# A shared expert moved from a recurrent scan into the routing stage, and two scans written out

### What is the reference?

```python
# Layer 2, scan
next_h = tanh(prev_h @ Wh + xw)                      # 512 steps
# Layer 2, feed-forward
h = _layernorm(x, ln_g, ln_b).reshape(Tn, D)
logits = h @ Wr
top_vals, top_idx = jax.lax.top_k(logits, 2)         # gates, positions, capacity 732 an expert
routed = ...                                         # 7 experts on the rows sent to them
shared = jax.nn.silu(h @ W1s) * (h @ W3s) @ W2s      # D_FF = 1024, all 4096 rows
out = routed + SHARED_SCALE * shared
# Layer 3, scan
A = xw_t + prev_h @ Wh
next_c = f * prev_c + i * g
next_h = o * jnp.tanh(next_c)
```

### What was edited?

- Layer 2's scan no longer runs the shared expert. The slots are 17 instead of 18 and all written out, with constants in the place of loop registers. The state's tiles are 32 columns wide, of which 8 hold the state and 24 are zero, and the recurrent matmuls take up to 32 columns, so that the zeros are added to the sums of later steps. The projection of a chunk beyond the last one is left out.
- The routing block runs the shared expert: 8 chunks of 512 columns, 8 units each (two times two matmuls up, a sigmoid, two products, two matmuls down). VectorE and ScalarE take up the units behind their routing work; TensorE does the first two units ahead of its routing matmuls. The shared weights' tiles then serve as the second buffer of the experts' weights, which expert 1's load waits for.
- The zeros for the experts' input go out from 128 partitions, eight runs each, instead of 122 partitions of six rows.
- The LSTM's loop is written out, and the projection of a chunk beyond its last one is left out.

```diff
             pe.wait_ge(split, 1)
-            with hinted_loop(nc, pe, PAIRS) as i:
+            for i in range(PAIRS):
                 for p in range(2):
                     for s in range(STEPS):
                         at = s * B
@@ -340,8 +340,9 @@
                                     last = recur(m, k, state, (O_,))
                             last.then_inc(o_pre[m], 1)
 
-                        for piece in pieces[s * len(pieces) // STEPS:(s + 1) * len(pieces) // STEPS]:
-                            project(1 - p, i * (2 * COLS) + (p + 1) * COLS, piece)
+                        if i * 2 + p + 1 < 2 * PAIRS:
+                            for piece in pieces[s * len(pieces) // STEPS:(s + 1) * len(pieces) // STEPS]:
+                                project(1 - p, i * (2 * COLS) + (p + 1) * COLS, piece)
...
-def layer2_scan(nc, sem, xT, cT, ident, hN, scores, Wx, Wh, bias, h0, Wr, ln_g, ln_b, W1s, W3s, W2s):
+def layer2_scan(nc, sem, xT, cT, ident, hN, scores, Wx, Wh, bias, h0, Wr, ln_g, ln_b,
...
-        hi, lo = sb("hi", [P, KC, B], F16), sb("lo", [P, KC, B], F16)
+        hi_w, lo_w = sb("hi", [P, KC, 4 * B], F16), sb("lo", [P, KC, 4 * B], F16)
+        hi, lo = hi_w[:, :, 0:B], lo_w[:, :, 0:B]
...
-        def all_slots(eng, slot):
-
-
-            slot(0, 0, None, None)
-            slot(1, 1, 0, None)
-            with hinted_loop(nc, eng, NCH // 2 - 1) as i:
-                for p in range(2):
-                    slot(p, i * 2 + (p + 2), i * 2 + (p + 1), i * 2 + p)
-            slot(0, None, NCH - 1, NCH - 2)
-            slot(1, None, None, NCH - 1)
+        def all_slots(slot):
+
+            for n in range(NCH + 1):
+                slot(n % 2, n if n < NCH else None, n - 1 if n else None)
...
-            for tile, w in ((w1, W1s), (w3, W3s), (w2, W2s)):
-                sp.dma_start(tile[:], chunks(w)).then_inc(f_loaded, 16)
+            for tile, w in shared_w:
+                sp.dma_start(tile[:], chunks(w)).then_inc(w_loaded, 16)
+            sp.wait_ge(w_loaded, 16 * 3)
...
-            def slot(p, c, l, s):
+            def slot(p, c, l):
                 for step in range(STEPS):
                     at = step // 2 * B
-                    if step == 0 and s is not None:
-                        pe.wait_ge(c_ready, s + 2)
-                    for gap, (state, ready) in enumerate(((hi, hi_ready), (lo, lo_ready))):
+                    n = min(4 * B, HALF - at)
+                    for gap, (state, ready) in enumerate(((hi_w, hi_ready), (lo_w, lo_ready))):
                         if c is not None:
                             pe.wait_ge(ready, c * STEPS + (step + 1))
                             for m in range(KC):
-                                last = recurrent(nc, pre[p][step % 2][:, m, at:at + B], wp,
-                                                 slice(m * P, (m + 1) * P), state)
+                                last = recurrent(nc, pre[p][step % 2][:, m, at:at + n], wp,
+                                                 slice(m * P, (m + 1) * P), state[:, :, 0:n])
                             if gap == 1:
                                 last.then_inc(pre_ready, 1)
-                        if s is not None:
-                            for item in at_gap.get(2 * step + gap, ()):
-                                shared(s, item)
                         if l is not None and gap == 1:
                             norm(l, step)
-                    if c is not None:
+                    if c is not None and c + 1 < NCH:
                         for piece in pieces[step * len(pieces) // STEPS:(step + 1) * len(pieces) // STEPS]:
                             project(1 - p, c * COLS + COLS, piece)
...
+            for state in (hi_w, lo_w):
+                ch.link(nc.vector.memset(state[:], 0.0))
+            nc.vector.tensor_copy(hi, last).then_inc(hi_ready, 1)
...
+    WIDE = 512
+    WIDES = N // WIDE
...
-        w1, w3, w2 = sb("w1", [P, 2, KC, F]), sb("w3", [P, 2, KC, F]), sb("w2", [P, 2, FC, D])
+        w1s, w3s, w2s = (tile for tile, _ in shared_w)
+        w1, w3, w2 = ((sb(n, shape), other) for n, shape, other in (
+            ("w1", [P, KC, F], w1s), ("w3", [P, KC, F], w3s), ("w2", [P, FC, D], w2s)))
...
-                sp.dma_start(xe.rearrange("(e p t) d -> p e (t d)", p=RP, t=RT),
-                             zeros[:].unsqueeze(1).broadcast_to([RP, E, RT * D])).then_inc(zeroed, 16)
-                for e in range(2):
-                    load_w13(sp, e)
-                    load_w2(sp, e)
+                sp.dma_start(xe.rearrange("n d -> (n d)").rearrange("(p j c) -> p j c", p=P, j=8),
+                             zeros[:].unsqueeze(1).broadcast_to([P, 8, ROWS * D // (8 * P)])).then_inc(zeroed, 16)
+                load_w13(sp, 0)
+                load_w2(sp, 0)
                 sp.wait_ge(zeroed, 16)
+                sp.wait_ge(ab_pre, WIDES * FC)
+                load_w13(sp, 1)
+                sp.wait_ge(o_pre, WIDES)
+                load_w2(sp, 1)
 
...
+                def up(c, f):
+                    u = c * FC + f
+                    if u >= 2:
+                        pe.wait_ge(hid_ready, u - 1)
+                    for w, dst in ((w1s, a_ps), (w3s, b_ps)):
+                        for k in range(KC):
+                            last = nc.tensor.matmul(dst[u % 2][:], w[:, k, f * P:(f + 1) * P],
+                                                    cT[:, k, c * WIDE:(c + 1) * WIDE], start=(k == 0), stop=(k == KC - 1))
+                    last.then_inc(ab_pre, 1)
+
+                def down(c, f):
+                    u = c * FC + f
+                    if f == 0 and c:
+                        pe.wait_ge(x_ready, c)
+                    pe.wait_ge(hid_ready, u + 1)
+                    for k in range(KC):
+                        last = nc.tensor.matmul(o_ps[k][:], w2s[:, f, k * P:(k + 1) * P], hid[:, u % 2, :],
+                                                start=(f == 0), stop=(f == FC - 1))
+                    if f == FC - 1:
+                        last.then_inc(o_pre, 1)
+
                 m = masks.rearrange("p t j e -> p (t j e)")
+                up(0, 0)
+                up(0, 1)
                 pe.wait_ge(masked, 1)
                 nc.tensor.matmul(t_ps[:], same.rearrange("p t b -> p (t b)"), m, start=True, stop=True)
                 nc.tensor.matmul(r_ps[:], lower.rearrange("p t b -> p (t b)"), m, start=True,
                                  stop=True).then_inc(ranked, 1)
                 pe.wait_ge(of_b_ready, 1)
-                nc.tensor.matmul(b_ps[:, 0, :], earlier[:], of_b[:], start=True, stop=True)
-                nc.tensor.matmul(b_ps[:, 1, :], every[:], of_b[:], start=True, stop=True).then_inc(b_pre, 1)
+                pe.wait_ge(tot_read, 1)
+                nc.tensor.matmul(t_ps[:, 0:JE], earlier[:], of_b[:], start=True, stop=True)
+                nc.tensor.matmul(t_ps[:, JE:2 * JE], every[:], of_b[:], start=True, stop=True).then_inc(b_pre, 1)
+                for u in range(2, WIDES * FC):
+                    down((u - 2) // FC, (u - 2) % FC)
+                    up(u // FC, u % FC)
+                for f in range(FC - 2, FC):
+                    down(WIDES - 1, f)
...
+                for u in range(WIDES * FC):
+                    act.wait_ge(ab_pre, u + 1)
+                    if u:
+                        act.wait_ge(silu_ready, u)
+                    nc.scalar.activation(sig[:], a_ps[u % 2][:], ACT.Sigmoid).then_inc(sig_ready, 1)
...
+                def shared(u):
+                    dve.wait_ge(sig_ready, u + 1)
+                    nc.vector.tensor_tensor(silu[:, u % 2, :], a_ps[u % 2][:], sig[:], ALU.mult).then_inc(silu_ready, 1)
+                    dve.wait_ge(silu_ready, u + 1)
+                    if u >= 2 and (u - 2) % FC == FC - 1:
+                        dve.wait_ge(o_pre, (u - 2) // FC + 1)
+                    nc.vector.tensor_tensor(hid[:, u % 2, :], b_ps[u % 2][:], silu[:, u % 2, :],
+                                            ALU.mult).then_inc(hid_ready, 1)
+
+                def add(c):
+                    dve.wait_ge(o_pre, c + 1)
+                    for k in range(KC):
+                        x = xT[:, k, c * WIDE:(c + 1) * WIDE]
+                        last = nc.vector.tensor_tensor(x, o_ps[k][:], x, ALU.add)
+                    last.then_inc(x_ready, 1)
+
+                for u in range(WIDES * FC):
+                    shared(u)
+                    if u >= FC and u % FC == 1:
+                        add(u // FC - 1)
+                add(WIDES - 1)
```

More of the change, by code:

```diff
@@ L354, in _ @@
             back = scale_register(nc, "l3_back", col[:, 3:4])
-            with hinted_loop(nc, act, PAIRS) as i:
+            for i in range(PAIRS):
                 for p in range(2):
@@ L388, in _ @@
                 nc.vector.tensor_tensor(lo[1][:, m], last, hi[1][:, m], ALU.subtract).then_inc(lo_ready[m], 1)
-            with hinted_loop(nc, dve, PAIRS) as i:
+            for i in range(PAIRS):
```

(74 more changed lines are left out.)

10 lines of the change are left out of this document (4 added, 6 removed).

### What does the profiler show before the change?

How to read it: one execution, slowest core, us unless ns; L and a number is a source line. 1 busy time by engine, 2 the same in 40 slices (tenths; PEclk the granted TensorE clock), 3 DMA queues, 4 the chain that set the end, 5 groups by cost and what they waited for, 6 DMA issues and landing times. The chain is left out here.

```text
span 5644.8 us, 206200 instructions
## 1 busy us (share of the span) xinstructions
PE 4681.8 (83%) x84750; PEld 3937.8 (70%) x84750; DVE 2460.2 (44%) x13849; ACT 1573.0 (28%) x9151; POOL 610.8 (11%) x597
## 2 busy tenths in 40 slices
PE   6775558999999998599999149975999999998566
PEld 5774137888888887488888026654999999997233
DVE  1113854555555554134444112325555555555221
ACT  2221222333333333122222001111444444443111
POOL 0000000111111111100100130003000000000244
PEclk6555565899999999789999569985555555555788
DMA  0000010334334444400000213203000000000243
GB/s 35 2 2 17 0 48 3 109 131 141 129 137 141 141 140 165 168 2 2 2 2 2 93 41 87 71 22 98 4 4 4 4 4 4 4 4 4 74 89 76
DMA packets 136721, 311.49 MB, mean 55 GB/s; under 512 B 17508, under 2 KB 104832, under 8 KB 120236
## 3 DMA queue, kind: packets, MB, share of 16 engines
q0 software_dynamic: 41856, 188.63, 10.5%
q1 hardware_dynamic: 88858, 104.96, 5.8%
q10 hardware_dynamic: 5138, 5.25, 0.3%
HBM read 238.61 MB, written 63.71 MB: 54 GB/s over the span
## 5 line engine op out<-in xcount | busy, mean ns | idle before, releaser
L319 PE MATMUL l_ifg<-l_lo,l_wp 128*128 128x8 f16 x12288 | 568.5, 169 | 4.8 <-DVE l_lo L413 3.7
L319 PE MATMUL l_ifg<-l_hi,l_wp 128*128 128x8 f16 x12288 | 560.9, 169 | 9.7 <-DVE l_hi L408 9.0
L319 PEld LDWEIGHTS l_ifg<-l_hi,l_wp 128*128 128x128 f16 x12288 | 452.4, 105 | 109.8 <-DVE l_hi L408 109.8
L319 PEld LDWEIGHTS l_ifg<-l_lo,l_wp 128*128 128x128 f16 x12288 | 461.9, 105 | 7.5 <-DVE l_lo L413 6.2
L362 ACT ACTIVATE l_s_if<-l_ifg 128x16 f32<-128x16 f32 x1024 | 188.0, 184 | 660.8 <-PE l_ifg L319 598.8
L1017 PE MATMUL l_ps_h<-l_rowsT,l_wbuf 128*128 128x128 f32 x1920 | 344.0, 299 | 26.4 <-issue 18.8
L397 DVE TENSOR_TENSOR l_fc<-l_s_if,l_cell 128x8 f32<-128x8 f32 x1024 | 170.7, 167 | 366.9 <-ACT l_s_if L362 365.2
L298 PE MATMUL l_ifg<-x_T,l_wx 128*128 (+1 forms) x792 | 302.8, 488 | 20.3 <-DVE l_wx L382 20.3
L1027 PE MATMUL l_ps_y<-l_wbuf,l_hid 128*128 128x256 f32 x960 | 300.8, 410 | 5.9 <-DVE l_y L1233 5.9
L1017 PEld LDWEIGHTS l_ps_h<-l_rowsT,l_wbuf 128*128 128x128 f32 x1920 | 272.2, 197 | 37.3 <-issue 22.8
L118 PE MATMUL l_pre<-l_hi,l_wp 128*128 128x8 f16 x4096 | 196.2, 171 | 106.0 <-ACT l_hi L211 106.0
(11 more groups left out here) (414 smaller groups left out, 11083.4 us busy)
## 6 DMA issues: line engine op xcount, KB each, us to landing
l2f_w<-in_L_ffn_W_dram SPq DMA_DIRECT2D x21, 1024.0 KB, 13.8
l_rows<-l_expert_in SPq DMA_DIRECT2D x120, 128.0 KB
l_expert_out<-l_y SPq DMA_DIRECT2D x120, 128.0 KB
l3e_w<-in_L_ffn_w_dram SPq DMA_DIRECT2D x48, 256.0 KB, 3.2
expert_in<-l2r_zeros SPq DMA_DIRECT2D x1, 5124.0 KB
l2e_rows<-expert_in SPq DMA_DIRECT2D x7, 732.0 KB
expert_out<-l2e_y ACTq DMA_DIRECT2D x7, 732.0 KB
x_T<-in_xT_dram SPq DMA_DIRECT2D x1, 4096.0 KB, 12.8
```

The costliest lines, as they stand in the source:

```text
L319: last = nc.tensor.matmul(sums(p, g, m)[:, at:at + B], wp[:, part, k, cols(g, m)], state[j][:, k], start=False, stop=True, skip_group_chec ...
```

### How long did it take before?

| | us |
|---|---|
| median of three (5652.96 to 5659.5) | 5658.6 |
| the profiled execution, its own time | 5646.69 |
| the profiled execution, span | 5644.8 |
| TensorE busy in the span (granted clock 0.744 on average) | 4681.8 |
| VectorE busy | 2460.2 |
| ScalarE busy | 1573.0 |

### What did the forecast say?

TensorE was taken to limit the old Layer 2 scan, the chain TensorE, ScalarE, VectorE the changed one. Layer 2 gains about 14 us, the LSTM 30, the clock perhaps 15: 5602 us, range 5540 to 5650.

### What happened to the run time?

The kernel now needs 0.57% more time.

The changed kernel takes 5688.54 us (median of five, 5679.7 to 5690.85), the kernel before 5657.35 us beside it (5652.61 and 5654.54 us beside the experiments below): a ratio of 1.0057, 95% interval [1.0042, 1.0071]. It is slower, by some 31 us.

The account below looks back on a forecast made before the run.

Parts of the forecast that it names:

- the clock's 15 us: Layer 2 scan: perhaps 15 us less if the 32 columns raise the scan's clock.
- the scan's tail: Two slots behind the Layer 2 scan shrink to one of layer norm alone, an estimated 13 us: 28 us less.
- the scan's pace without the shared expert: Layer 2 scan: steps of 1.29 us follow Layer 0's 0.953 us over 512 steps, about 172 us less.
- the 190 us of TensorE's idle time: Routing stage: the shared expert's returning work fills TensorE's idle 190.4 us, and only the rest lengthens the stage.
- the earlier scattering: Routing stage: zeros land sooner than the 100.3 us GpSimd waits for them; the gain is hidden behind the shared expert.
- 186 us forecast: Routing stage: lengthened by 186 us, the part of the shared expert's work that TensorE's idle time does not take.
- 24 us for the seven ends: Routing stage: at seven chunk ends TensorE waits 3.4 us for a sigmoid, two products and two additions, 24 us.
- 20 us for VectorE's routing: Routing stage: VectorE's routing comes first and delays the shared expert's start by some 20 us.
- the 660 that I had read from two steps: Layer 2 scan before the change: two steps take 2.58 us, 1.29 us each, 660 us for 512.
- The strongest way that I had named to a slower kernel: Layer 2 scan: clock stays at 1.2 GHz, 24 added columns cost 0.32 us a step, 164 us, about 5765 us; slower 0.13.
- 30 us to loop edges and register waits: LSTM: writing it out removes 16 loop edges and register waits, an estimated 30 us less.

### Why was the prediction wrong?

**The main cause.** The shared expert costs more in the routing block than it cost in the scan. Left out of the kernel before, it saves 164 us (5652.61 to 5488.73); left out of the changed kernel, it saves 294 us (5688.54 to 5394.58). The move alone thus loses 130 us. Both kernels without the shared expert ran once, and executions of one kernel lie 10 to 20 us apart, so this is good to about that much. The rest of the change gains 94 us between the two kernels without the shared expert, and the two together are the 36 us by which 5688.54 stands above 5652.61 (31 against the 5657.35 us taken beside it). Put the other way round: the kernel before with the zeros' new layout and the written-out LSTM, but with the shared expert still in the scan, took 5571.83 us, 83 us less than the 5654.54 us of the kernel before beside it.

**Which terms of the forecast failed.** The terms of the forecast came to 59 us of gain; between the profiled executions 42 us of loss was measured. The scan gained 43 us less than forecast, the routing block grew by 25 us more, the LSTM gained 23 us less, and the clock's 15 us did not come; the scan's tail gave back 7. The largest failed step is the scan's pace without the shared expert, which put the layer norm that stays there at nothing.

**Why the places differ.** The shared expert is 64 units of 5.15 us, 330 us of TensorE at full clock (in the trace three groups of four matmuls that start 1.72 us apart). In the scan half of that was free, for two reasons. The recurrence leaves TensorE idle while ScalarE and VectorE make the next state: without the shared expert, in the kernel before, it is idle for 54 of 300 us, which makes an estimated 100 of the scan's 563 us. That is not all. Of the shared expert's 16 chunks of 256 columns in that kernel, 14 ran inside the scan: 290 us of matmuls (eight units of 2.59 us a chunk), which lengthened it by 119 us (563.1 to 681.8). So they cost 171 us less than they lasted, some 70 more than the idle time. With them the granted clock was 0.91 to 0.99, without them 0.50, and the matmuls of the input projection lasted 274 ns with and 491 ns without them: the matmuls that stayed became shorter. That this makes up the 70 us is argued from these numbers and no run shows it by itself. The routing block has nothing of that kind to offer beyond its own length, and without the shared expert that is 132 us. It begins with 25 us in which VectorE's routing holds back all but two units; after that TensorE is the longest engine of the stage, and what it waits and works there lengthens the kernel.

**Where I compared with the wrong thing.** I set the 190 us of TensorE's idle time in the old routing block against the shared expert's matmuls, and called the earlier scattering a gain hidden behind them. The sum was right as far as it went (186 us forecast, 211 measured), but 77 us of that idle time were due to the old layout of the zeros, which the same change replaces: with the zeros' layout and the written-out LSTM alone, TensorE's wait before the first expert fell from 190.4 to 113.4 us. The layout is worth 78 us of the stage in the kernels without the shared expert too (209.9 to 132.2 us). The move spent a gain that the change had already made.

**The routing block, 25 us longer than forecast.** I counted 24 us for the seven ends of a 512-column chunk at which TensorE waits for a sigmoid, two products and two additions. The waits were as forecast (23.3 us, 3.33 each). The step left out what follows: the granted clock falls to 1.2 GHz behind each wait, and the next two groups of four matmuls take 3.78 and 2.93 us in place of 1.88. That is 2.95 us more at the first and up to 3.13 at the others, 21 us. With VectorE's addition moved ahead of the next unit's products both went, and the kernel took 5639.39 us, 49 us less, against 44 by this count. The Trainium skill, "TensorE: Matmul & The Clock Gate", section "What's actually happening", calls the throttled clock the default that activity releases; the trace agrees, with 0.53 granted from 3028 to 3032 us, behind the wait, and 1.00 from 3032 us on. That these 21 us come near to the whole 25 is partly luck, because two more terms were wrong and nearly cancel. The first expert's rows are loaded only behind the stage, and TensorE waits 24.4 us for them after its last shared matmul; I had counted all of the 190.4 us as free to fill. Against that, I had added 20 us for VectorE's routing, though the block's first 19 us (209.7 - 190.4) already lay outside that idle time.

**The scan, 43 us short of its gain.** I expected it to come down to the 0.953 us a step of Layer 0's scan, which has the same recurrence. It came down to 1.08, which is 65 us over that pace; 22 us of them do not count against the gain, since the scan before was 681.8 us long and not the 660 that I had read from two steps. What failed is the comparison: Layer 0's scan has no layer norm beside it. The first 32 steps of the changed scan have none either, and they last 31.24 us, 0.976 us each; at that pace the scan would be 499 us long, so 54 us of its 552.9 come with the layer norm, and 11 us over Layer 0's pace remain without it. Of the steps beside the layer norm, the two on which GpSimd's products fall take 2.03 and 1.34 us, since VectorE's subtraction of 0.18 us lasts 1.24 and 0.56; without the products the scan is 14 us shorter. The other 40 us of the layer norm stand beside its transposes, router matmuls and VectorE operations in the timeline; no run took those away one by one. The Trainium skill, "SBUF — State Buffer", section "Who interferes with whom", says that a VectorE instruction with two inputs in SBUF contends with a GpSimd instruction that reads SBUF, and that the one issued second blocks. The trace agrees: the subtraction has two such inputs and ends with GpSimd's instruction.

**The clock, 15 us that did not come.** I allowed 15 us for the 32 columns raising the scan's clock. They raise it from 0.50 to 0.56, and the changed kernel with recurrent matmuls of 8 columns took 5687.02 us, the same time. The strongest way that I had named to a slower kernel, the added columns paid in full by each of 16 matmuls in the chain, 164 us, did not happen either: with 8 columns the kernel would have been that much faster. The kernel became slower by another way.

**The LSTM, 23 us short of its gain.** I put down 30 us to loop edges and register waits that writing it out would remove, from ScalarE's 70.8 us of idle time ahead of the second tanh. The idle time shrank by 13 us and the scan by 7.1 of 1285 us. Most of that idle time did not belong to the loop: 57.6 us of it stayed when the loop went, and what ends it stays open.

**What was right.** The scan's tail (28 us less forecast, 35 measured), the seven waits themselves, and that the scatters no longer end the stage.

### What carries over to other kernels?

Filler work on an engine can cost much less than it lasts, so measure it by leaving it out at the old place (164 us here, for 330 us of matmuls) before offering it a new one, and measure the new place as it will be after all other edits: 77 of the 190 us of idle time that were to take the work were themselves a wait that the same change removed. Where an engine is to be the stage's limit, look for every place where it waits for a slower neighbour at the end of a chunk. Here one exchange of two lines on VectorE was worth 49 us, because the wait also cost the clock behind it. A pace taken from another scan holds only for steps with the same work beside them: here the first slot, without a layer norm, kept it nearly (0.976 us a step), and the others did not.

### What did the runs show of the hardware?

- Taking the shared expert's fp32 matmuls out of the scan, in the kernel before, lowered TensorE's granted clock from 0.91 to 0.50 (2400 to 2700 us). The steps without other work hardly became longer: 0.92 us (2708.01 to 2708.93 us before, clock 0.99) against 0.95 (2917.36 to 2918.31 in the changed kernel, whose scan has 0.56). Such a step of this recurrence hardly depends on the clock.
- The clock's record is not always the matmuls' clock. In the run without GpSimd's products Layer 0's scan is listed with 1.00 from 100 to 400 us, in the changed kernel with 0.50; TensorE was busy 235.38 and 235.63 us in it, its fp32 projection matmuls lasted 491 ns in both, and the scan took 491 us in both (27.55 to 518.69 and 28.02 to 518.74).
- Zeros sent from 122 partitions moved at 53 GB/s with a DMA share of 0.13 (3142 to 3182 us before), and the same 5124 KB from 128 partitions at 408 GB/s with a share of 1.02 (2958 to 2968 us after), 17.1 us to landing. The Trainium skill, "DMA: Bandwidth & Descriptors", section "Why a DMA increments its semaphore by 16 and not by 1", says that the number of DMA engines is the largest up to 16 that divides the slowest dimensions of both sides, which gives 2 of 16 for 122 and 16 for 128. The shares agree.
- A VectorE operation of 0.18 us on the critical chain stretched to 1.24 us under a GpSimd product of 1.26 us.
